# Moving two additions and a sum of squares of a chunked recurrence from VectorE to TensorE and ScalarE, and splitting the reads 10 and 6

### Which function is being tuned?

```python
def step(state, inp):                       # gated delta rule, per token
    q_t, k_t, v_t, g_t, b_t = inp
    state = state * jnp.exp(g_t)[..., None, None]
    v_err = (v_t - jnp.einsum('bhkv,bhk->bhv', state, k_t)) * b_t[..., None]
    state = state + jnp.einsum('bhk,bhv->bhkv', k_t, v_err)
    o_t = jnp.einsum('bhkv,bhk->bhv', state, q_t) * scale
    return (state, o_t)
...
normed_reads = _rmsnorm(reads, mnorm_scale).reshape(b, s, d)
fused = jnp.concatenate([normed_reads, normed_p20], axis=-1)
projected = fused @ out_W + out_b
return jax.nn.sigmoid(gate_in) * projected
...
def step(carry, xs):                        # second recurrence, after x = x + attn and a layer norm
    r, state = carry
    qt, kt, vt = xs
    r = decay * r + kt * vt
    retained = (qt * r).reshape(B, D)
    inp = retained @ Wi.T + bi
    gate = jax.nn.sigmoid(inp @ Wg.T + bg)
    blended = gate * state + (1.0 - gate) * inp
    state = jnp.tanh(blended @ A.T + inp @ Bm.T)
    out = state @ Wo.T + bo                 # added to x
    return ((r, state), out)
```

### What was edited?

The sum of the squares of a chunk's reads (before a VectorE reduction and a GpSimd addition) becomes nine products with the identity that add up in PSUM, and ScalarE copies the sum out. The residual `xT` is no longer added on VectorE ahead of the layer norm: the centering matrix multiplies `xT` and the projected part one after the other into the same PSUM. The final residual update becomes two identity products, at places 10 and 11 of the chunk, ahead of the output product, and a ScalarE evacuation with the bias at `LEAD + CH + 2` = 47. GpSimd's reads are made for 10 and then 6 tokens of each chunk, before 8 and 8. A list of semaphore names is left out below.

```diff
@@ -571,7 +571,7 @@
     FIRST = CH + LEAD
     X_BANKS = (4, 5, 6, 3)
     SQUARED = 6
-    HALF = CH // 2
+    READ_AT = (0, 10, CH)
     WINDOW = S + CH + LEAD
     LAST_T = S + 48
     FILL_FROM = CH + 15
@@ -610,7 +610,6 @@
         center, mean_col = sb("r_center", [P, D]), sb("r_mean_col", [P, 1])
         minus_A = sb("r_minus_A", [P, D])
         osq = gbt[:, :, :].rearrange("p h (c t) -> p h c t", t=CH)
-        part = of_chunk(K.xnT[:, 14 * D:16 * D])
         ln_sq, weighted, fed_in = (sb("r_" + n, [P, CH, B]) for n in ("ln_sq", "weighted", "fed_in"))
         var, rstd = sb("r_var", [P, 2]), sb("r_rstd", [P, 2])
         inp, rest = (of_chunk(t[:, :, :].rearrange("p h t -> p (h t)")) for t in (rk2, rk))
@@ -725,11 +724,12 @@
 
                 def read(i):
 
-                    steps, ahead = slice(i * HALF + 1, (i + 1) * HALF + 1), 6 * i
-                    pool.wait_ge(s["step"], 8 * ((i + 1) * HALF + 1))
+                    a, b = (i // 2 * CH + at for at in READ_AT[i % 2:i % 2 + 2])
+                    steps, ahead = slice(a + 1, b + 1), 6 * i
+                    pool.wait_ge(s["step"], 8 * (b + 1))
                     for h in range(2):
                         hv = hist[:, steps, h, :, 0:HD]
-                        g.tensor_tensor(out=hv, in0=hv, in1=q_of(h, i * HALF, HALF), op=ALU.mult).then_inc(s["folded"], 1)
+                        g.tensor_tensor(out=hv, in0=hv, in1=q_of(h, a, b - a), op=ALU.mult).then_inc(s["folded"], 1)
                     for w in (HD // 2, HD // 4):
                         for h in range(2):
                             pool.wait_ge(s["folded"], ahead + (1 if w == HD // 2 else 3) + h)
@@ -737,7 +737,7 @@
                                             in1=hist[:, steps, h, :, w:2 * w], op=ALU.add).then_inc(s["folded"], 1)
                     for h in range(2):
                         pool.wait_ge(s["folded"], ahead + 5 + h)
-                        g.tensor_tensor(out=vv[:, h, :, i * HALF:(i + 1) * HALF].rearrange("p c t -> p t c"),
+                        g.tensor_tensor(out=vv[:, h, :, a:b].rearrange("p c t -> p t c"),
                                         in0=hist[:, steps, h, :, 0], in1=hist[:, steps, h, :, 1],
                                         op=ALU.add).then_inc(s["reads"], 1)
                 for c in range(NCH + 1):
@@ -751,9 +751,6 @@
                             pool.wait_ge(s["rstd_mm"], c - 1)
                         g.tensor_tensor(out=rstd[:, :], in0=var[:, :], in1=half[:, 0, 0:2], op=ALU.pow).then_inc(s["rstd"], 1)
                     if c < NCH:
-                        pool.wait_ge(s["read_sums"], c + 1)
-                        g.tensor_tensor(out=ms[:, :, :], in0=ms[:, :, :], in1=q_eps[:, :, c * CH:(c + 1) * CH],
-                                        op=ALU.add).then_inc(s["mean_sq"], 1)
                         pool.wait_ge(s["mean_sq"], c + 1)
                         if c:
                             pool.wait_ge(s["o_ready"], c)
@@ -784,26 +781,42 @@
                 pe.wait_ge(s["out_W"], 1)
                 pe.wait_ge(s["consts"], 2)
                 pe.wait_ge(s["minus_A"], 1)
-                for t in range(FILL_FROM, LAST_T):
+                for t in range(CH + SQUARED, LAST_T):
                     n = t - FIRST + 1
                     if 0 < n < S:
                         pe.wait_ge(s["gated"], n)
                         nc.tensor.matmul(step_cols(n), K.wt["L0_xattn_A"], gs[:, n % 2, :], start=False, stop=True,
                                          skip_group_check=True).then_inc(s["fed"], 1)
-                    if t < WINDOW - CH // 2:
+                    if FILL_FROM <= t < WINDOW - CH // 2:
 
                         if t == FILL_FROM:
                             keep_busy(nc, K, half_bank(0, 1), 1)
                             keep_busy(nc, K, half_bank(1, 1), 1)
                         keep_busy(nc, K, half_bank((n // CH + 1) % 2, 1), 6 if t < S else 4, start=False)
+                    c = chunk_at(t, SQUARED)
+                    if c >= 0:
+
+                        pe.wait_ge(s["q_eps"], 1)
+                        sums = K.bank[6][:, CH * B:CH * B + 2 * CH].rearrange("p (h t) -> p h t", h=2)
+                        nc.tensor.matmul(sums, K.ident[:, :], q_eps[:, :, c * CH:(c + 1) * CH], start=True, stop=False,
+                                         skip_group_check=True)
+                        pe.wait_ge(s["read_sq"], c + 1)
+                        for i in range(HD):
+                            last = nc.tensor.matmul(sums, K.ident[:, :], osq[:, :, i, :], start=False, stop=(i == HD - 1),
+                                                    skip_group_check=True)
+                        last.then_inc(s["read_sums"], 1)
                     c = chunk_at(t, 17)
                     if c >= 0:
 
                         if c:
-                            pe.wait_ge(s["x1_part"], c)
+                            pe.wait_ge(s["x1"], c)
                         nc.tensor.matmul(half_bank(2), K.out_W[:, 1, :],
                                          K.npT[:, :].rearrange("p (b t) -> p t b", t=S)[:, c * CH:(c + 1) * CH, :],
                                          start=True, stop=False, skip_group_check=True)
+                        if c:
+                            pe.wait_ge(s["weighted"], c)
+                        nc.tensor.matmul(half_bank(3), center[:, :], flat3(times(xT, c)), start=True, stop=False,
+                                         skip_group_check=True)
                     c = chunk_at(t, 18)
                     if c >= 0:
                         pe.wait_ge(s["loaded"], 16 * (c + 1))
@@ -813,9 +826,7 @@
                     if c >= 0:
 
                         pe.wait_ge(s["x1"], c + 1)
-                        if c:
-                            pe.wait_ge(s["weighted"], c)
-                        nc.tensor.matmul(half_bank(3), center[:, :], flat3(times(x1, c)), start=True, stop=True,
+                        nc.tensor.matmul(half_bank(3), center[:, :], flat3(times(x1, c)), start=False, stop=True,
                                          skip_group_check=True).then_inc(s["centered"], 1)
                     c = chunk_at(t, 21)
                     if c >= 0:
@@ -854,12 +865,17 @@
                         pe.wait_ge(s["rest"], c + 1)
                         nc.tensor.matmul(half_bank(c % 2), minus_A[:, :], flat3(rest[:, :, :]), start=False, stop=False,
                                          skip_group_check=True).then_inc(s["base_mm"], 1)
+                    for i, t_in in enumerate((xT, x1)):
+                        c = chunk_at(t, LEAD + CH - 3 + i)
+                        if c >= 0:
+                            if c and i == 0:
+                                pe.wait_ge(s["x2"], c)
+                            nc.tensor.matmul(half_bank(6), K.ident[:, :], flat3(times(t_in, c)), start=(i == 0), stop=False,
+                                             skip_group_check=True)
                     c = chunk_at(t, LEAD + CH)
                     if c >= 0:
                         pe.wait_ge(s["state"], CH * (c + 1))
-                        if c:
-                            pe.wait_ge(s["x2"], c)
-                        nc.tensor.matmul(half_bank(6), K.wt["L0_xattn_Wo"], flat3(state[:, c % 2, :, :]), start=True, stop=True,
+                        nc.tensor.matmul(half_bank(6), K.wt["L0_xattn_Wo"], flat3(state[:, c % 2, :, :]), start=False, stop=True,
                                          skip_group_check=True).then_inc(s["out_mm"], 1)
                     if TURN_AT <= t < COPY_AT:
                         pe.wait_ge(s["w_quant"], STAGES * len(tiles))
@@ -924,9 +940,14 @@
                     c = chunk_at(t, SQUARED)
                     if c >= 0:
                         act.wait_ge(s["reads"], 4 * (c + 1) if c < NCH - 1 else 4 * c + 2)
+                        nc.scalar.activation(osq[:, :, :, :], vv[:, :, :, c * CH:(c + 1) * CH], ACT.Square).then_inc(s["read_sq"], 1)
+                    c = chunk_at(t, SQUARED + 1)
+                    if c >= 0:
+                        act.wait_ge(s["read_sums"], c + 1)
                         if c:
-                            act.wait_ge(s["read_sums"], c)
-                        nc.scalar.activation(osq[:, :, :, :], vv[:, :, :, c * CH:(c + 1) * CH], ACT.Square).then_inc(s["read_sq"], 1)
+                            act.wait_ge(s["o_inverse"], c)
+                        nc.scalar.activation(ms[:, :, :].rearrange("p h t -> p (h t)"), K.bank[6][:, CH * B:CH * B + 2 * CH],
+                                             ACT.Copy).then_inc(s["mean_sq"], 1)
                     c = chunk_at(t, 21)
                     if c >= 0:
                         act.wait_ge(s["centered"], c + 1)
@@ -952,6 +973,10 @@
                             act.wait_ge(s["fed"], CH * (c - 1) - 1)
                         nc.scalar.activation(flat3(gate[:, c % 2, :, :]), half_bank(5, 1), ACT.Sigmoid,
```

(25 more changed lines are left out.)

### Where does the old version spend its time?

The page is one execution under the profiler, slowest core; times in us unless marked ns, Lnnn a source line. Parts: engine busy times, 40 slices in busy tenths (PEclk is TensorE's granted clock), DMA queues, the critical chain, the costliest instruction groups (busy, mean ns, idle before and its releaser), DMA issues. The chain is left out here.

```text
span 795.5 us, 15460 instructions
## 1 busy us (share of the span) xinstructions
PE 585.7 (74%) x5442; PEld 342.1 (43%) x5442; DVE 594.5 (75%) x2051; ACT 409.6 (51%) x857; POOL 267.0 (34%) x328
## 2 busy tenths in 40 slices
PE   2999214477878876994546699989999976999164
PEld 1536113265555554663114366564333321556112
DVE  6699699998998999654775578756488884453887
ACT  3543465454544543223443467647588863776254
POOL 6200049787566752300000200010499981002000
PEclk9999756589998999897558789998899995999555
DMA  3000950000000000001000000000000000000001
GB/s 79 0 1 30 312 121 20 14 15 8 8 15 14 1 15 14 14 1 51 4 0 0 2 3 5 4 2 1 2 0 1 1 0 1 2 2 3 0 0 53
DMA packets 36687, 16.28 MB, mean 20 GB/s; under 512 B 21570, under 2 KB 34434, under 8 KB 36226
## 3 DMA queue, kind: packets, MB, share of 16 engines
q1 hardware_dynamic: 36610, 15.29, 7.6%
HBM read 10.05 MB, written 5.24 MB: 19 GB/s over the span
## 5 line engine op out<-in xcount | busy, mean ns | idle before, releaser
L555 PE MATMUL ps<-bandmask,identb 128*128 128x256 bf16 (+1 forms) x864 | 144.8, 304 | 4.4 <-ACT retained L914 4.4
L555 PEld LDWEIGHTS ps<-bandmask,identb 128*128 128x128 bf16 x864 | 87.7, 114 | 50.2 <-issue 28.4
L892 ACT ACTIVATE r_decayed<-r_hist,gb 128x64 f32<-128x64 f32 x256 | 74.9, 340 | 59.6 <-DVE r_hist L1061 58.2
L791 PE MATMUL ps<-ctrl_W,WT 128*128 128x16 f32 x254 | 48.1, 265 | 34.4 <-DVE ctrl_W L1070 33.0
L791 PEld LDWEIGHTS ps<-ctrl_W,WT 128*128 128x128 f32 x254 | 43.2, 202 | 64.2 <-DVE ctrl_W L1070 59.8
L923 ACT ACTIVATE ctrl_W<-ps 128x16 f32<-128x16 f32 x128 | 23.4, 183 | 74.7 <-PE ps L791 60.6
L2059 DVE TENSOR_REDUCE tops<-ps 128x8 f32<-128x1024 f32 x32 | 39.2, 1225 | 18.1 <-PE ps L1945 18.1
L732 POOL TENSOR_TENSOR r_hist<-r_hist,heads_q 128x512 f32<-128x512 f32 x28 | 44.9, 1628 | 21.3 <-DVE r_hist L1061 21.3
L2038 POOL TENSOR_TENSOR t_halves<-t_e 128x512 f32<-128x512 f32 x32 | 40.7, 1271 | 28.7 <-ACT t_e L2009 28.1
L1061 DVE TENSOR_TENSOR r_hist<-r_decayed,ps 128x64 f32<-128x64 f32 x256 | 46.0, 215 | 5.2 <-ACT r_decayed L892 3.5
L1070 DVE TENSOR_TENSOR ctrl_W<-ctrl_W,tail 128x16 f32<-128x16 f32 x127 | 32.4, 255 | 22.3 <-ACT ctrl_W L923 22.0
(11 more groups left out here) (428 smaller groups left out, 1375.6 us busy)
## 6 DMA issues: line engine op xcount, KB each, us to landing
qkv_dram<-f_qkv SPq DMA_DIRECT2D x3, 1024.0 KB, 6.4
heads_k<-qkv_dram SPq DMA_DIRECT2D x1, 1024.0 KB, 7.8
heads_v<-qkv_dram SPq DMA_DIRECT2D x1, 1024.0 KB, 9.8
heads_q<-qkv_dram SPq DMA_DIRECT2D x1, 1024.0 KB, 5.1
o_dram<-r_o SPq DMA_DIRECT2D x8, 128.0 KB, 1.7
r_oT<-o_dram SPq DMA_DIRECT2D x8, 128.0 KB, 3.0
out_dram<-x_res SPq DMA_DIRECT2D x4, 256.0 KB, 2.4
xnT<-in_L_ffn_w_dram SPq DMA_DIRECT2D x2, 256.0 KB, 3.5
```

Of the source, the lines that this page charges most:

```text
L555: nc.tensor.matmul(out, K.identb[:, :], K.bandmask[:, 0:out.shape[-1] // S, :].rearrange("p a k -> p (a k)"), start=start, stop=True, skip ...
L791: nc.tensor.matmul(step_cols(n), K.wt["L0_xattn_A"], gs[:, n % 2, :], start=False, stop=True, skip_group_check=True).then_inc(s["fed"], 1)
L892: nc.scalar.activation(decayed[:, h, :, :], hist[:, t, h, :, 0:HD], ACT.Copy, scale=gam[:, h, t:t + 1]).then_inc(s["decayed"], 1)
```

### How long did it take before?

| what | before |
|---|---|
| median of 3 runs | 795.4 us (792.34 to 796.33) |
| the profiled execution, its own time | 797.23 us |
| its span | 795.5 us |
| busy TensorE / VectorE / ScalarE / GpSimd over the span | 74 / 75 / 51 / 34% |
| VectorE busy from 204 to 230 us | 24.27 of 26.00 us |
| ScalarE, GpSimd busy in the same stretch | 12.72, 17.31 us |
| VectorE busy from 310 to 330, 330 to 350 us | 14.55, 12.63 of 20.00 us each |

### Faster or slower?

New time over old: 1.019, so slower.

The changed kernel takes 811.56 us (median, 808.43 to 812.96), against 794.02 us (792.34 to 796.33) for the kernel before, of which 795.4 us was the median of the first three runs: ratio 1.019, 95% interval 1.0141 to 1.0238. It is slower, by about 15 to 18 us.

A forecast was written before the change was run, and what follows sets the result against it. VectorE was taken to set the pace, eight operations in a row in each of 128 steps. Terms 6.9 - 5.0 + 3 + 2 + 1 = 8 us, put at 6 for possible overlap, gave 801.5 us, range 791 to 808.

The forecast's parts named there:

- The sums: Square sums as nine TensorE products ahead of the rstd product: VectorE about 1.15 us later per chunk, 6.9 us over six.
- the first: First chunk: ScalarE, which also scales the state, waits for the square sums at half clock, about 2 us.
- the tail: Part bound by the state chain: 1 us more.
- the string: The nine f32 square-sum products on TensorE, 18 trace entries at 0.09 us each: 1.6 to 1.8 us.
- The reads of 10 and 6 tokens: GpSimd's reads split 10 and 6: moves the same work, given no cost.
- The residual products: Three more 256-column TensorE products per chunk delay the next step's state product: 0.5 us per chunk, 3 us.
- the two removed VectorE operations: Residual addition (425 ns) and biased residual update (478 ns) leave VectorE inside the scan: 5.0 us given back.
- the overlap: Stalls may overlap with waits caused by GpSimd's reads: likeliest loss put at 6 us instead of 8.

### Why was the prediction right in direction and too low?

**The cause.** The kernel became slower mainly because the square sums moved to TensorE. Nine f32 products there (18 entries, 1.93 us at full clock) stand in program order between a step's fill products and the product that spreads rstd, and VectorE, which sets the pace, waits 1.74 us for that one in a chunk. All such waits come to 13.5 us, against 0.8 before. With the sums put back on VectorE and all else changed the kernel took 1.001 times the time of before (0.997 to 1.005); with the sums alone moved it took 1.0178 times (1.0106 to 1.0249). The loop of steps, which holds most of the loss, lasted 271.1 us before and 285.5 us after.

**The sums: right, a little low.** The prediction put them at 6.9 us for six chunks, 2 for the first and 1 in the tail, 9.9 in all; moved alone they lengthened the loop by 10.9 us. It estimated 1.6 to 1.8 us for the string; it took 1.93. In the first chunk VectorE idled 3.97 us, or 3.4 after the reduction of 0.58 that it is spared, where 2 were allowed.

**The reads of 10 and 6 tokens: the step that failed.** The prediction said that the split "moves the same work" and gave it nothing. Alone it cost 7.8 us of the loop, ratio 1.0068 (1.0026 to 1.0111); in the changed kernel, going back to 8 and 8 took 8.7 us off the loop and brought the ratio from 1.019 to 1.0103 (1.007 to 1.0135). The work was the same, but it came in longer instructions. State times gate, a VectorE operation of 0.17 us, ends only with the GpSimd instruction of 1.99 us that it meets, TensorE then waits 1.72 us, and its granted clock falls to half: four times between 190 and 300 us, where before it fell once. Most of the cost is the half clock, as far as the traces show: VectorE waited 8.6 us instead of 3.6 for tanh in the 128 steps, while state times gate itself was busy no longer than before. With the 10-token instructions cut into two of 5 tokens the same reads cost 1.6 us of the loop. The trace of before showed the first half of this already, beside the reads of 8 tokens, in the line for GpSimd's multiplication, for state times gate and for the state product:

```profile
276.10 3.31 POOL L732 TENSOR_TENSOR r_hist<-r_hist,heads_q 128x512 f32<-128x512 f32 x2
...
276.36 1.31 DVE L1070 TENSOR_TENSOR ctrl_W<-ctrl_W,tail 128x16 f32<-128x16 f32 x1
...
277.73 0.39 PE L791 MATMUL ps<-ctrl_W,WT 128*128 128x16 f32 x2 [1.37 <-DVE ctrl_W L1070]
```

The cost is not a constant of the reads. With the sums back on VectorE and the residual moved, the same reads stretched state times gate to 1.67 us as well, yet TensorE, with a residual product in between, waited 1.29 us, the clock stayed at 1.00 from 210 to 310 us, and the loop was 2.0 us shorter than before.

**The residual products: a cost that was not there.** They were to cost 3 us of the 5 that the two removed VectorE operations give back. The kernel with sums and residual moved has a loop 5.1 us shorter than that with the sums alone, so about all of the 5 came back, and the products cost nothing that shows. Beside the reads of 10 and 6 tokens, with the sums on VectorE, the move gained more, 9.8 us (278.9 to 269.1).

**The sum.** Without the reads, the terms gave 8 us, of which the prediction kept 6 "since stalls may overlap". The changed kernel with reads of 8 and 8 shows 5.8 us in its loop and 1.0103, about 8 us, in the times. The 801.5 us were thus near what the rest of the change costs (803.73 us measured), but partly by luck: the 3 us for the residual products were not there, the sums cost 1 us more, and no run shows the overlap for which 2 were taken off. The 811.56 measured lies outside 791 to 808 by the reads.

**What stays open.** The parts don't add up exactly: the loop lost 10.9 us to the sums in the kernel before and 16.4 (285.5 less 269.1) in the changed one. Where GpSimd's instructions meet VectorE's and when the clock falls depends on how all else is shifted: in the kernel before TensorE waited 1.38 us at one such place and the clock fell, and 1.37 us at another, as above, and it did not. So the share of each part depends on which others are in. The residual's move was not run by itself in the kernel before, and neither were sums and larger reads together without it. That the residual products spare the clock by filling TensorE's wait is argued from the timelines, not tested.

### What carries over to other kernels?

Work taken off the busiest engine is only won if it lands where that engine does not wait for it: look at what stands behind it in the receiving engine's order, and count a string of products as one block of time (here 1.93 us against 0.4 us of slack). Look at how long one GpSimd instruction lasts beside VectorE, not only at the sum of the work: a VectorE operation of 0.17 us lasted 1.66 beside a multiplication of 1.99 us, though it was not held up beside a power of 5.43 us. Then ask what TensorE has to do in that time. When a fine-grained loop keeps TensorE's clock up with fill, a longer wait in it may be paid twice, once as the wait and once at half clock.

### What did the runs show of the hardware?

- An f32 product of 32 columns with the same identity took two entries of 0.107 us each in a string at full clock (18 in 1.93 us), and 16 entries took 3.60 us at the half clock of the first chunk, though its stationary matrix was the same each time; every entry had its own weight load (128 loads for 128 entries of line 805).
- A granted clock at half turned six fill products from 0.81 into 1.44 us. It came in the kernel before with the larger reads alone after TensorE had waited 1.72 and 0.90 us in neighbouring steps, and in the changed kernel around a wait of 2.19 us. With reads of 8 and 8 in the changed kernel it did not fall between 190 and 300 us. The length of one such wait does not decide it: in the kernel before the clock fell after a wait of 1.38 us that ended at 248.88, and stayed full after one of 1.37 us that ended at 277.73.
- State times gate (two SBUF inputs, 16 columns) took 0.17 us free, in the kernel before with reads of 8 tokens at most 1.32 us, with instructions of 10 tokens at most 1.67 and of 5 at most 0.92. Beside GpSimd's powers, 5.43 us each, it took 0.18 us or less in the changed kernel, all 20 times.
